# A graph layer on one core: blocks built by thirds, earlier gathers, shorter checks, zeros moved to ScalarE

## The chip, the core and the metric

The kernel runs on one core of one Trainium2 chip. A core has TensorE (PE, with its weight loads shown apart as PEld), VectorE (DVE), ScalarE (ACT), GpSimd (POOL) and SyncE (SP), each with its own queue of instructions that runs in order; they meet only at semaphores. The time is the device time of one execution, in microseconds.

## The reference, cut to what matters

```python
h = relu(layernorm(x))                                  # 12500 nodes x 128
msg = relu(h[src] @ W1a.T) @ W1b.T                      # 212500 edges, sorted by dst
agg = segment_sum(msg, dst) / max(count(dst), 1)
agg = layernorm(agg) * ln1_g + ln1_b
fx  = layernorm(h + (h - agg) * w) * ln2_g + ln2_b
out = x + relu(concat(fx, agg) @ W2a.T) @ W2b.T
```

The sum over edges commutes with `W1b`, so the kernel sums `relu(h @ W1a.T)` of the sources per destination and multiplies by `W1b` once per node.

## The kernel before, in words

**First stage.** The 12500 nodes are 98 tiles of 128 rows, handled in 14 batches of 7. Each batch is normalised, turned, multiplied by `W1a` and passed through relu; the result, the message of each node, is kept in SBUF (`x_all`) and also stored to a table in HBM (`messages`, semaphores `r_out`). Meanwhile POOL gathers 64 tiles of source rows of `x` (L506). Then DVE prepares keys from the destination numbers (`find_keys`, L989 to L1062): it subtracts bases, reduces maxima and minima into `bad`, adds twelve comparisons one after another into `bad[:, 8:9]` (L1057), each waiting for the one before, and PE sums that over partitions. The result is a flag (`flag_set`). Every engine loads it and branches: if the numbers lie in the expected ranges, the fast branch runs, which is the case here.

**The fast branch** is one schedule of ticks, written out for each engine with the same tick numbers. The 1661 tiles of 128 edges are 36 first tiles (`PRE`), then 32 periods of 50, then 25 last ones. In each period 36 tiles are *gathered* and 14 are *dense*; a tick handles one gathered tile, so a period has 36 ticks (`TICKS`), the schedule ticks 0 to 1227.

- *Gathered tiles:* POOL fetches 128 messages by index from the HBM table into one of 4 chunk buffers of 6 tiles (`gather`, L517; `got`). It waits at the first tile of chunk s until PE has used chunk s-3 less one (`chunk_used`), so it can be four chunks, 24 tiles, ahead. Two tiles in each period are not gathered: they are computed from the rows fetched in the first stage (`turn_raw`, `multiply_raw`). DVE makes the one-hot of a chunk (`ready_hot`, L1185) and its counts (`ready_counts`, L1191), PE multiplies (`add_tile`, L659), DVE adds the chunk's 64 columns to the running sums (`add_chunk`, L1199).
- *Dense tiles:* for each of the 14, DVE makes a one-hot over 128 columns for the low seven bits of the source (`low`, L1177) and a mask `R` over 12 columns for each of the 98 node tiles (L1178, `ready_block`). PE multiplies the two (`build`, L671) into PSUM, ACT copies the result into the block matrix `A` in SBUF at a column offset that it reads from a register (`take_block`, L843; the 14 offsets of a period are loaded into registers by `columns_of`, L830, just ahead of the period's first block). When all blocks of a half are in, PE multiplies `A` by the messages, split into three bf16 parts, one node tile after another (`apply`, L683, 98 in a period), into `psD`; DVE adds that up (`sum_dense`, `add_dense`, `shift`).
- *Halves:* the 98 node tiles are two halves of 50 and 48 (`HI`, `HIS`), so a period has 28 blocks. The PSUM area `psA` is one buffer of two banks: a block is two matmuls of 300 or 288 columns, one for each bank, and one copy reads both. `build` waits for `r_set` (the mask) and for `taken`, the copy of the block just before it. The masks `R` have two buffers.
- *Order within a tick on PE:* the gathered tile, the steps of the node tiles, the build, then some three applies. DVE makes a block's mask one tick ahead, at the end of its tick.
- *Node tiles:* when a destination tile is complete, 16 ticks of small steps (`node_h` to `residual`) finish it, alternating between PE, ACT and DVE. Three are finished in a period.
- *Conversion:* during the first 36 ticks ACT and DVE split the messages of each batch into three bf16 parts (`high_part`, `rest_of`, `mid_part`, `low_part`; L823, L1161, L827, L1165). The 14 first blocks of period 0 lie in these ticks too.

Zeros: POOL clears the first half of `A` ahead of the flag (L510), DVE the second half at tick 35 (L1336) and the running sums `both` right behind the flag (L1294).

Of the kernel before, what the change touches and what calls it, by code (L numbers as in the profile page):

```python
# [39 lines left out]
def gnn_kernel(nc, x, src, dst, W1a, W1b, ln1_g, ln1_b, w, ln2_g, ln2_b, W2a, W2b, out):  # L40
# [22 lines left out]
    assert all((b - a) % 2 == 0 and (b - a) // 2 * DWIN <= 512 for a, b in HIS)  # L63
# [96 lines left out]
    def build_of(b):  # L160
        return b // (2 * DN), b // DN % 2, b % DN

    NBUILD = 2 * DN * NP
    build_tick = {b: (PRE - 1) * b // DN for b in range(DN)}
    for b in range(DN, NBUILD):
        half, j = b // DN - 1, b % DN
        build_tick[b] = PRE + HALF * half + 1 + int(1.2 * j)
    build_at = {p: b for b, p in build_tick.items()}

    def applies_at(p):  # L170
        r, o = (p - PRE) // TICKS, (p - PRE) % TICKS
        if 0 <= r < NP and 2 <= o < HALF:
            i, n = o - 2, HALF - 2
            return r, range(HI * i // n, HI * (i + 1) // n)
        if 0 <= r < NP and o >= HALF:
            i, n = o - HALF, HALF
            return r, range(HI + (NT - HI) * i // n, HI + (NT - HI) * (i + 1) // n)
        return r, range(0)
# [14 lines left out]
    with ExitStack() as ctx:  # L193
# [26 lines left out]
        blocks = sb("blocks", [P, HI * STRIDE])  # L220
        A = blocks[:, :].bitcast(BF16).rearrange("p (h i c) -> p h i c", h=2, c=STRIDE)
# [7 lines left out]
        ones_hot = sb("ones_hot", [P, HI * DWIN + DN * P // 2])  # L229
        R = ones_hot[:, 0:HI * DWIN].bitcast(BF16).rearrange("p (q c) -> p q c", q=2)  # L230
        low = ones_hot[:, HI * DWIN:HI * DWIN + DN * P // 2].bitcast(BF16).rearrange("p (j c) -> p j c", j=DN)
# [15 lines left out]
        RB = HI * STRIDE - 2 * BATCH * D  # L247
# [4 lines left out]
        past = part(blocks, 4 * BATCH * D + 2 * ND, NP, DN)  # L252
        assert 4 * BATCH * D + 3 * ND <= RB
# [14 lines left out]
        bad = sb("bad", [P, 16])  # L268
# [50 lines left out]
        psA = ps[:, 2:4, :]  # L319
# [14 lines left out]
        a_zero = sem("a_zero")  # L334
# [36 lines left out]
        def _(sp):  # L371
# [76 lines left out]
            with sp.If(flag == 0):  # L448
# [3 lines left out]
                for t in range(NT):  # L452
                    if start[t] + 20 > start[late] and (t == 0 or start[t - 1] + 20 <= start[late]):
                        sp.wait_ge(applied, 2 * NP)
# [34 lines left out]
        def _(pool):  # L489
# [22 lines left out]
            for q in range(2):  # L512
                pool.wait_ge(r_out[q], 16 * (NB // 2))
            flag = pool.value_load(flag_i[0:1, 0:1], min_val=0, max_val=1)

# [4 lines left out]

            with pool.If(flag == 0):
                for s in range(NS):
                    if s >= 4:
                        pool.wait_ge(chunk_used, s - 3)
                    for k in range(chunk_tiles(s)):
                        if raw_of(s, k) is None:
                            at = chunk_first(s) + k
                            gather(s, k, idx[:, at:at + 1]).then_inc(got[s % 4][k], 16)
            with pool.Else():
                def gather_tile(j, first):  # L530
# [11 lines left out]
        def _(pe):  # L542
# [56 lines left out]
            nc.tensor.matmul(ps[0:1, 7, 0:1], ones[:, 0:1], bad[:, 8:9], start=True, stop=True).then_inc(bad_summed, 1)  # L599
# [64 lines left out]
            def build(b):  # L664
                batch, h, j = build_of(b)
                n = (HIS[h][1] - HIS[h][0]) // 2 * DWIN
                pe.wait_ge(r_set, b + 1)
                if b:
                    pe.wait_ge(taken, b)
# [5 lines left out]
            def apply(r, hi):  # L675
                h = hi >= HI
                if hi in (0, HI):
                    pe.wait_ge(taken, 2 * DN * r + DN * (h + 1))
# [6 lines left out]
                if hi in (HI - 1, NT - 1):  # L685
                    last.then_inc(applied, 1)
# [715 lines left out]
```

## Time and profile before

| | |
|---|---|
| median of 3 runs | 1729.86 us (1726.89 to 1734.82) |
| the profiled execution | 1730.5 us, of which the span of its instructions is 1728.6 us |
| PE busy | 1438.9 us (83%) |
| PEld busy | 1127.4 us (65%) |
| DVE busy | 1124.9 us (65%) |
| ACT busy | 930.6 us (54%) |
| POOL busy | 1188.0 us (69%) |
| DMA, mean over the span | 63 GB/s |

The page gives these shares over the whole span. The kernel has four stages with different limits, so a share is to be read stage by stage: the first stage up to the flag (to about 110 us), the 36 first ticks (to about 171 us), the 32 periods, and the tail of some 33 us in which the last node tiles are finished. The chain of waits, followed back from the last instruction, gives PE 54%, DVE 16% and ACT 13%. The 1.9 us between the execution's time and its span lie around the instructions.

### The profile page before, as it was taken

What the parts mean: (1) busy time and instruction counts of PE and PEld (TensorE: products, weight loads), DVE (VectorE), ACT (ScalarE), POOL (GpSimd) and SP (SyncE); (2) the same over time, 40 slices, a digit from 0 to 9 for tenths busy, and PEclk for the clock granted to TensorE, in tenths of its full rate; (3) what the DMA queues carried; (4) which work ended last, traced back from release to release, by engine and by line L of the source; (5) the groups of instructions that cost most, each with busy time, mean ns of one, the idle gap of its engine ahead of it and who ended that gap; (6) DMA issues with size and microseconds to landing.
All of it is one profiled execution on the core that took longest, in us unless ns stands there. A gap on an engine that the chain in (4) does not pass through costs nothing.

```text
span 1728.6 us, 32974 instructions
## 1 busy us (share of the span) xinstructions
PE 1438.9 (83%) x9983; PEld 1127.4 (65%) x9983; DVE 1124.9 (65%) x3947; ACT 930.6 (54%) x1993; POOL 1188.0 (69%) x1224
## 2 busy tenths in 40 slices
PE   4626888889888898888888888988888988888887
PEld 3514666667666676666676666766666766666676
DVE  5788466666666665666666666666666666666664
ACT  4825455555555555555555555555555555555542
POOL 7748777777767676667667676766666676766672
PEclk7955999999999999999999999999999999999996
DMA  8711222222222222222222222222222222222221
GB/s 220 216 28 43 53 57 62 62 61 56 60 55 59 56 58 52 55 53 59 59 53 60 56 57 56 59 53 58 53 57 57 54 58 56 59 56 56 55 57 37
DMA packets 98740, 109.31 MB, mean 63 GB/s; under 512 B 25158, under 2 KB 79162, under 8 KB 98570
## 3 DMA queue, kind: packets, MB, share of 16 engines
q0 software_dynamic: 38816, 79.57, 17.8%
q1 hardware_dynamic: 59754, 27.67, 5.8%
q8 instruction: 82, 1.34, 0.3%
q14 instruction: 88, 0.72, 0.1%
HBM read 94.33 MB, written 12.82 MB: 62 GB/s over the span
## 4 chain that ended last, share of the span: by engine, by line
PE 54%; DVE 16%; ACT 13%; issue 8%; ACTq 4%; POOL 3%; DMA 1%; DVEq 1%; SPq 0%; POOLq 0%
PE ps L683 18%; PE ps L671 16%; ACT blocks L843 9%; PE ps L659 6%; POOL gh L517 3%; ACTq L830 3%; DVE ones_hot L1178 2%; DVE gh L1185 2%; PE ps L630 2%; PE ps L612 2%; ACT nodes L853 1%; DVE nodes L1274 1%; PE ps L631 1%; DVE nodes L1227 1%; PE ps L575 1%
## 5 line engine op out<-in xcount | busy, mean ns | idle before, releaser
L517 POOL DMA_INDIRECT gh<-messages,idx x1149 | 1120.7, 975 | 492.3 <-issue 349.4
L843 ACT CAST blocks<-ps 128x600 f32 (+1 forms) x896 | 612.5, 684 | 537.3 <-PE ps L671 482.1
L683 PE MATMUL ps<-mem,blocks 128*128 128x385 bf16 x3136 | 705.5, 332 | 0.0
L671 PE MATMUL ps<-ones_hot 128*128 128x300 bf16 (+1 forms) x1792 | 383.3, 296 | 196.4 <-ACT blocks L843 121.1
L659 PEld LDWEIGHTS ps<-gh 128*128 128x128 f32 x2426 | 430.2, 199 | 88.6 <-DMA gh<-messages,idx 26.0
L659 PE MATMUL ps<-gh 128*128 128x64 f32 x2426 | 429.9, 261 | 17.1 <-DMA gh<-messages,idx 16.7
L683 PEld LDWEIGHTS ps<-mem,blocks 128*128 128x128 bf16 x3136 | 315.1, 102 | 119.2 <-issue 2.8
L1178 DVE TENSOR_SCALAR ones_hot<-iota_r,key 128x600 bf16<-128x600 f16 (+1 forms) x896 | 329.2, 373 | 16.6 <-PE ps L671 16.1
L671 PEld LDWEIGHTS ps<-ones_hot 128*128 128x128 bf16 x1792 | 133.8, 102 | 280.7 <-DVE ones_hot L1178 173.6
L1199 DVE TENSOR_TENSOR nodes<-nodes,ps 128x128 f32 x203 | 58.6, 288 | 271.5 <-PE ps L659 269.3
L1191 DVE TENSOR_REDUCE hot_sum<-gh 128x64 f32<-128x384 f32 x203 | 160.9, 793 | 0.2
L1177 DVE TENSOR_SCALAR ones_hot<-iota_l,idx 128x128 bf16<-128x128 bf16 x448 | 122.7, 274 | 24.1 <-PE ps L671 23.7
L1185 DVE TENSOR_TENSOR gh<-iota_n,key 128x384 f32<-128x384 f32 x203 | 111.3, 548 | 1.4 <-issue 1.4
L1245 DVE BATCH_NORM_STATS2 st<-ps 128x6 f32<-128x128 f32 x98 | 29.2, 298 | 84.4 <-PE ps L613 84.4
L651 PEld LDWEIGHTS ps<-hot_sum,ones 128*128 128x128 f32 x406 | 73.6, 196 | 15.9 <-DVE hot_sum L1191 2.9
L862 ACT ACTIVATE small<-small 128x1 f32<-128x1 f32 x98 | 19.9, 203 | 100.2 <-DVE small L1254 99.6
L651 PE MATMUL ps<-hot_sum,ones 128*128 128x64 f32 x406 | 69.1, 252 | 2.8 <-DVE hot_sum L1191 2.8
L866 ACT ACTIVATE nodes<-ps,vec 128x128 f32<-128x128 f32 x95 | 43.7, 460 | 36.5 <-PE ps L617 36.5
L506 POOL DMA_INDIRECT mem<-in_x_dram,idx x54 | 51.7, 958 | 16.5 <-issue 16.5
L1271 DVE RECIPROCAL small<-small 128x1 f32<-128x1 f32 x98 | 16.0, 163 | 53.6 <-ACT small L871 53.5
L853 ACT ACTIVATE nodes<-nodes,nm_all,rs_all 128x128 f32<-128x128 f32 x95 | 46.7, 492 | 2.6 <-DMA nodes<-in_x_dram 2.4
L612 PE MATMUL ps<-w_T,nodes 128*128 128x128 f32 x196 | 44.0, 307 | 3.7 <-DVE nodes L1199 1.7
(194 smaller groups left out, 1588.3 us busy)
## 6 DMA issues: line engine op xcount, KB each, us to landing
gh<-messages,idx POOLq DMA_INDIRECT x1149, 2.5
nodes<-in_x_dram SPq DMA_DIRECT2D x95, 64.0 KB
out_dram<-nodes SPq DMA_DIRECT2D x95, 64.0 KB
mem<-in_x_dram SPq DMA_DIRECT2D x13, 448.0 KB
messages<-mem SPq DMA_DIRECT2D x12, 448.0 KB, 3.6
messages<-blocks SPq DMA_DIRECT2D x2, 448.0 KB, 3.1
mem<-in_x_dram,idx POOLq DMA_INDIRECT x54
gh<-in_src_dram SPq DMA_DIRECT2D x1, 768.0 KB
```

The source lines that it names most:

```text
L517: return nc.gpsimd.indirect_dma_start(out=gat[:, s % 4, k * D:(k + 1) * D], out_offset=None, in_=table, in_offset=bass.IndirectOffsetOnAxi ...
L612: nc.tensor.matmul(pSum[q], totals, W1bT, start=True, stop=True)
L651: nc.tensor.matmul(psC[s % 2], ones[:, :], hot_sum[:, s % 4, :], start=True, stop=True)
L659: last = nc.tensor.matmul(psS[s % 2], gat[:, s % 4, k * D:(k + 1) * D], hot[:, s % 4, k, :], start=k == 0, stop=k == n - 1)
L671: last = nc.tensor.matmul(psA[:, i, 0:n], low[:, j, :], R[:, b % 2, i * n:(i + 1) * n], start=True, stop=True)
L683: last = nc.tensor.matmul(psD, A[:, int(h), hi - HIS[h][0], 0:DCOL], parts[:, hi, 0:3 * D + 1], start=hi == 0, stop=hi == NT - 1)
L843: nc.scalar.copy(A[:, h, 0:2 * n, ds(at, DWIN)].rearrange("p (b i) c -> p b i c", b=2), psA[:, :, 0:n * DWIN].rearrange("p b (i c) -> p b ...
L853: nc.scalar.activation(hn[q], xn[q], ACT.Relu, scale=rs_all[:, ds(t, 1)], bias=nm_all[:, ds(t, 1)]).then_inc(u_h, 1)
L1177: nc.vector.tensor_scalar(low[:, j, :], iota_l[:, :], key_low[:, at:at + 1], None, ALU.is_equal)
L1178: nc.vector.tensor_scalar(R[:, b % 2, 0:(hi1 - hi0) * DWIN], iota_r[:, hi0 * DWIN:hi1 * DWIN], key[:, at:at + 1], None, ALU.is_equal).then ...
L1185: nc.vector.tensor_tensor(hot[:, s % 4, 0:n, :], win.unsqueeze(1).broadcast_to([P, n, WIN]), key[:, a:a + n].unsqueeze(2).broadcast_to([P, ...
L1191: nc.vector.tensor_reduce(hot_sum[:, s % 4, :], hot[:, s % 4, 0:chunk_tiles(s), :].rearrange("p k w -> p w k"), AX.X, ALU.add).then_inc(ho ...
```

## The change

- **Thirds and two PSUM buffers.** `HI` becomes 33 and `HIS` three thirds of 33, 33 and 32 node tiles. A block has one matmul of 396 (384) columns into one bank, `psA[b % 2]`; `build` waits for the copy of the block before the last one. A period has 42 blocks, 14 for each third, spread over its 36 ticks (on six of the 36 two blocks fall). ACT makes 42 copies of a third each, and each waits explicitly for ACT's own copy before it, so that overlapping columns keep their order. `R` has three buffers. The applies of a period are spread evenly over ticks 2 to 35. A third's blocks begin one tick or more behind the last apply of the same third of the period before.
- **First gathers.** The 24 gathers of the first four chunks are issued ahead of POOL's wait for the flag, as soon as the table is stored.
- **Checks.** The twelve comparisons become two comparisons against a row of limits and one sum; two reductions over a row of 448 become reductions over 32. The limits are written by 13 small memsets at the start of DVE's queue.
- **Zeros.** POOL's memset goes; ACT writes the first 3584 columns of `blocks` and the running sums `both` ahead of the flag; DVE writes 1288 columns behind `find_places` and 1792 at tick 35.
- The first blocks of period 0 move from ticks 0 to 32 to ticks 14 to 49.

```diff
-    HI = (NT + NT // 2 % 2 + 1) // 2 // 2 * 2
-    HIS = ((0, HI), (HI, NT))
+    HI = -(-NT // 3)
+    HIS = ((0, HI), (HI, 2 * HI), (2 * HI, NT))
...
-        return b // (2 * DN), b // DN % 2, b % DN
...
+        return b // (3 * DN), b // DN % 3, b % DN
+
+    NBUILD = 3 * DN * NP
+    build_at = {}
+    for b in range(NBUILD):
+        r, h, j = build_of(b)
+        p = begins(r - 1) + 14 + TICKS // 3 * h + TICKS // 3 * j // DN
+        build_at[p] = build_at.get(p, []) + [b]
...
-        psA = ps[:, 2:4, :]
+        psA = [ps[:, 2 + q, :] for q in range(2)]
...
-            pool.wait_ge(m_r, NB)
-            nc.gpsimd.memset(blocks[:, 0:HI * STRIDE // 2], 0.0).then_inc(a_zero, 1)
-            pool.wait_ge(flag_set, 1)
...
+            for q in range(2):
+                pool.wait_ge(r_out[q], 16 * (NB // 2))
+            for s in range(4):
+                gather_chunk(s)
+            pool.wait_ge(flag_set, 1)
+            flag = pool.value_load(flag_i[0:1, 0:1], min_val=0, max_val=1)
...
-                if b:
-                    pe.wait_ge(taken, b)
-                for i in range(2):
-                    last = nc.tensor.matmul(psA[:, i, 0:n], low[:, j, :], R[:, b % 2, i * n:(i + 1) * n],
-                                            start=True, stop=True)
-                last.then_inc(built, 1)
+                if b >= 2:
+                    pe.wait_ge(taken, b - 1)
+                nc.tensor.matmul(psA[b % 2][:, 0:n], low[:, j, :], R[:, b % 3, 0:n],
+                                 start=True, stop=True).then_inc(built, 1)
...
-                    act.wait_ge(applied, 2 * batch - 1 + h)
+                    act.wait_ge(applied, 3 * batch - 2 + h)
...
+                if j:
+                    act.wait_ge(taken, b)
+                nc.scalar.copy(A[:, hi0:hi1, ds(at, DWIN)],
+                               psA[b % 2][:, 0:n].rearrange("p (i c) -> p i c", c=DWIN)).then_inc(taken, 1)
...
+            act.wait_ge(m_r, NB)
+            nc.scalar.activation(blocks[:, 0:4 * BATCH * D], ones[:, 0:1].broadcast_to([P, 4 * BATCH * D]),
+                                 ACT.Identity, scale=0.0).then_inc(a_zero, 1)
+            act.wait_ge(dst_turned, 1)
+            nc.scalar.activation(both.rearrange("p s k n -> p (s k n)"), ones[:, 0:1].broadcast_to([P, 4 * WIDTH]),
+                                 ACT.Identity, scale=0.0).then_inc(sums_set, 1)
...
+                nc.vector.tensor_tensor(hit[:, 0:9], bad[:, 0:9], limit[:, 0:9], ALU.is_ge)
+                nc.vector.tensor_tensor(hit[:, 9:13], bad[:, 9:13], limit[:, 9:13], ALU.is_lt).then_inc(prep, 1)
+                dve.wait_ge(prep, 8)
+                nc.vector.tensor_reduce(hit[:, 13:14], hit[:, 0:13], AX.X, ALU.add)
...
-                if b >= 2:
-                    dve.wait_ge(built, b - 1)
+                if b >= 3:
+                    dve.wait_ge(built, b - 2)
...
-                nc.vector.memset(both, 0.0).then_inc(sums_set, 1)
                 part_sources()
                 find_places()
+                dve.wait_ge(pos_made, 5)
+                nc.vector.memset(blocks[:, 4 * BATCH * D:RB], 0.0).then_inc(rest_zero, 1)
```

## Rows read from the trace of the kernel before

**Rows 1.** Stretches: us; busy PE, PEld, DVE, ACT, POOL (count); PEclk, DMA share, GB/s.

```profile
110.00:171.00 61.00, 33.37 (x116) 23.77 (x116) 55.01 (x105) 32.94 (x42) 49.14 (x39) 0.50 0.17 43
...
264.00:1600.00 1336.00, 1170.39 (x8285) 913.08 (x8284) 865.45 (x3075) 738.78 (x1593) 930.40 (x965) 0.98 0.22 57
```

**Rows 2.** The chain in order of time (start us, us, what): first and last long register load.

```profile
288.78 2.68 ACTq L830
...
1621.56 2.72 ACTq L830
```

**Rows 3.** Who waited for whom: us in total, times, longest us.

```profile
ACT blocks L843 <- PE ps L671: 482.1, 696, 7.6
...
DVE nodes L1199 <- PE ps L659: 269.3, 195, 3.0
PEld ps L671 <- DVE ones_hot L1178: 173.6, 309, 5.4
POOL gh L517 <- PE ps L659: 142.9, 139, 3.6
PE ps L671 <- ACT blocks L843: 121.1, 227, 2.9
...
PE ps L671 <- DVE ones_hot L1178: 61.3, 108, 5.2
...
ACT mem L823 <- DVE flag_i L1062: 24.8, 1, 24.8
```

**Rows 4.** Instructions by line and shape: count, busy us, mean ns, idle before and releaser.

```profile
L517 POOL DMA_INDIRECT gh<-messages,idx x1149 | 1120.7, 975 | 492.3 <-issue 349.4 <-PE ps L659 142.9
...
L843 ACT CAST blocks<-ps 128x600 f32 x448 | 310.9, 694 | 260.7 <-PE ps L671 209.3 <-issue 48.0
...
L1178 DVE TENSOR_SCALAR ones_hot<-iota_r,key 128x600 bf16<-128x600 f16 x448 | 171.8, 383 | 0.0
...
L858 ACT COPY nodes<-ps 128x128 f32<-128x128 f32 x95 | 25.3, 266 | 16.8 <-PE ps L608 12.1
```

**Rows 5.** PE in order of time, about two first blocks: start us, us, instructions, [idle before].

```profile
1048.96 0.33 PE L659 MATMUL ps<-gh 128*128 128x64 f32 x2
1049.13 0.42 PE L671 MATMUL ps<-ones_hot 128*128 128x300 bf16 x2
...
1052.99 0.42 PE L671 MATMUL ps<-ones_hot 128*128 128x300 bf16 x2 [2.28 <-ACT blocks L843]
...
1099.51 0.42 PE L671 MATMUL ps<-ones_hot 128*128 128x300 bf16 x2 [0.46 <-ACT blocks L843]
```

**Rows 6.** ACT in order of time, its copy at the first of these places.

```profile
1052.18 0.66 ACT L843 CAST blocks<-ps 128x600 f32 x1 [2.90 <-issue]
```

**Rows 7.** Busy time by stretch, the 3 us behind that wait of PE.

```profile
1053.00:1056.00 3.00, 3.00 (x13) 2.18 (x13) 1.60 (x8) 2.11 (x5) 1.59 (x2) 0.56 0.27 66
```

**Rows 8.** POOL in order of time: its memset, the first two gathers, two of the periods.

```profile
85.22 2.95 POOL L510 MEMSET blocks<- 128x3400 f32 x1
109.99 0.95 POOL L517 DMA_INDIRECT gh<-messages,idx  x1 [21.82 <-issue]
...
1002.09 0.94 POOL L517 DMA_INDIRECT gh<-messages,idx  x1 [0.30 <-issue]
1003.34 0.94 POOL L517 DMA_INDIRECT gh<-messages,idx  x1 [0.30 <-issue]
```

**Rows 9.** DVE in order of time: a reduction, the comparisons, two memsets.

```profile
101.94 0.81 DVE L1037 TENSOR_REDUCE bad<-ones_hot 1x1 f32<-1x651 f32 x1
...
105.59 2.29 DVE L1057 SCALAR_TENSOR_TENSOR bad<-bad 128x1 f32<-128x1 f32 x12
...
112.76 2.40 DVE L1294 MEMSET nodes<- 128x2816 f32 x1 [0.54 <-issue]
...
165.57 2.89 DVE L1336 MEMSET blocks<- 128x3400 f32 x1 [0.77 <-DVE mem L1166]
```

**Rows 10.** PE in order of time, near tick 32.

```profile
166.17 0.69 PE L659 MATMUL ps<-gh 128*128 128x64 f32 x2 [2.06 <-DMA gh<-messages,idx]
```

More of the change, by code:

```diff
@@ L58, in gnn_kernel @@
     NR0 = 10
-    HI = (NT + NT // 2 % 2 + 1) // 2 // 2 * 2
-    HIS = ((0, HI), (HI, NT))
+    HI = -(-NT // 3)
+    HIS = ((0, HI), (HI, 2 * HI), (2 * HI, NT))
     END = PRE + NP * TICKS + REST
     assert D == P and NT % BATCH == 0 and NB % 2 == 0 and 0 < REST and TAIL and EB * P >= ET
-    assert all((b - a) % 2 == 0 and (b - a) // 2 * DWIN <= 512 for a, b in HIS)
+    assert HI * DWIN <= 512
     def chunk_first(s):
@@ L160, in build_of @@
     def build_of(b):
-        return b // (2 * DN), b // DN % 2, b % DN
[L163 to L168, printed above, removed]
+        return b // (3 * DN), b // DN % 3, b % DN
[5 more added lines that the diff above has]
+        build_at[p] = build_at.get(p, []) + [b]
     def applies_at(p):
         r, o = (p - PRE) // TICKS, (p - PRE) % TICKS
[L172 to L177, printed above, removed]
+        if 0 <= r < NP and o >= 2:
+            i, n = o - 2, TICKS - 2
+            return r, range(NT * i // n, NT * (i + 1) // n)
         return r, range(0)
@@ L251, in gnn_kernel @@
         off_b = part(blocks, 4 * BATCH * D + ND, NP, DN)
-        past = part(blocks, 4 * BATCH * D + 2 * ND, NP, DN)
-        assert 4 * BATCH * D + 3 * ND <= RB
+        past = part(ones_hot, ND + NS + 1, NP, DN)
+        assert 4 * BATCH * D + 2 * ND <= RB and 2 * ND + NS + 1 <= RW + DN * P // 2
         rel = ones_hot[0:1, 0:ND + NS]
@@ L728, in _ @@
                         multiply_raw(g)
-                    if p in build_at:
-                        build(build_at[p])
+                    for b in build_at.get(p, ()):
+                        build(b)
                     r, his = applies_at(p)
@@ L970, in _ @@
             nc.vector.memset(dst_raw[:, EB - 1, :], N).then_inc(dst_pad, 1)
+            limits = (WIN, WIN, WIN, DWIN, WIDTH - WIN + 1, STRIDE - DWIN + 1, DWIN + 1, DCOL, WIDTH - P + 1, 0, 0, 0, 1)
+            for i, n in enumerate(limits):
+                nc.vector.memset(limit[:, i:i + 1], float(n))
             for r in range(NP + 1):
@@ L1335, in _ @@
                         dve.wait_ge(c_low, NB)
-                        nc.vector.memset(blocks[:, HI * STRIDE // 2:HI * STRIDE], 0.0).then_inc(a_zero, 1)
-                    if p + 1 in build_at:
-                        ready_block(build_at[p + 1])
+                        nc.vector.memset(blocks[:, RB:NT * STRIDE // 2], 0.0).then_inc(rest_zero, 1)
+                    for b in build_at.get(p + 1, ()):
+                        ready_block(b)
                     if p in convert_at:
```

110 lines of the change are left out of this document (51 added, 59 removed).

## The prediction

> **What bounds the kernel now.** I read the stretches first, to see which engine fills which stage; then the chain in order of time for the length of a period; then the waits, for what stops PE; then single instructions around those stops.
>
> From 264 to 1600 us PE is busy 1170.4 of 1336 us, 88%, and no other engine over 70% [rows 1]. The chain has a register load of ACT once in two periods at the same place; from the first such row to the last, 28 periods, it takes 1621.56 - 288.78 = 1332.78 us, so a period is 47.6 us [rows 2]. 32 of them make 1523 of 1729 us: whatever a period gains counts 32 times.
>
> What stops PE in a period is the build. Of the waits on PE, 121.1 us in 227 cases are for ACT's copy of the block before, and 61.3 us in 108 cases for DVE's mask [rows 3]. These numbers are too small: the matmuls at 1048.96 have 0.33 us on record, but the next one starts after 0.17 us [rows 5], so a stop begins some 0.16 us before the record ends. With 0.16 for each, ACT's copy stops PE for 121.1 + 227 x 0.16 = 157 us, 4.9 us a period, and the mask for 61.3 + 108 x 0.16 = 79 us, 2.5 us a period. PE without stops would need 47.6 - 7.4 = 40.2 us. ACT itself is not full: it waits 482.1 us for builds [rows 3]. The two wait for each other by turns, because there is one buffer.
>
> Second in line is POOL. It gathers 34 tiles in a period. One takes 0.94 us and 0.31 us pass to the next, 1.25 us from start to start [rows 8], and the mean of all is 0.975 us [rows 4], so 34 x 1.25 = 42.5 to 34 x (0.975 + 0.305) = 43.5 us. That it is ahead of PE shows in its 142.9 us of waiting for used chunks [rows 3], 4.5 us a period; 47.6 - 4.5 = 43.1 us is what POOL needs. This is a floor that the change doesn't move.
>
> In the first 36 ticks, 110 to 171 us, DVE is busy 55.0 of 61 us, and POOL starts its first gather only at 109.99, after 21.8 us of idle time [rows 1, 8]. Near the end of that stretch PE waits for gathers, 2.06 us before the tile at 166.17, while DVE has done its conversions by 165 us and its memset by 168.5 [rows 9, 10]. So POOL sets that end, with DVE close behind as second.
>
> **Part 1, thirds with two buffers.** PE: 42 matmuls of 396 columns in place of 56 of 288 or 300, the same 16464 columns; I count no gain. Its wait for the copy now looks back two blocks, a whole tick of over 1 us further, where a copy takes 0.69 us at 600 columns and 0.27 us at 128 [rows 4]. On a straight line through these two, a copy of 396 columns takes 0.27 + 268 x 0.00091 = 0.51 us. So in the ordinary tick the 4.9 us are gone. Two things come back.
>
> First, the register load. In every second period ACT spends 2.9 us on it ahead of the first block, and PE stops 2.28 us before the second; in the other periods 0.46 us [rows 5, 6]. New, the first two blocks share one tick and the third, a tick later, waits for the first copy: PE is exactly as far ahead as before. So the stops stay: (2.28 + 0.46 + 2 x 0.16) / 2 = 1.5 us a period. The granted clock behind the long one falls to 0.56 for 3 us [rows 7], and that stays in the 47.6 too. The bounds are 0 (ACT reaches the load earlier) and 2.4 (as long in every period); I take 1.5, since the load itself is the same.
>
> Second, DVE. Weight loads of builds waited for the mask 309 times, PE's matmuls only 108 times [rows 3]; behind some ACT stops the mask was hardly earlier. If all 309 became stops, that would be (173.6 + 309 x 0.16) / 32 = 7.0 us a period in place of 2.5, 4.5 us back; none would be 0. Most of the 201 others are weight loads that wait while PE still streams, and a mask one tick ahead is what the schedule keeps, so I take 0.5, nearer to the row of PE's own stops.
>
> DVE's own work: a mask costs 0.383 us at 600 columns [rows 4]; 42 at two thirds of the width, with a fixed share, are 42 x 0.27 = 11.3 against 28 x 0.37 = 10.4 us, 0.9 us a period on an engine that is 65% busy; it lies beside PE. ACT: 42 x 0.51 = 21.4 against 28 x 0.684 = 19.1 us, 2.3 us more, beside its 482.1 / 32 = 15 us of waiting in a period. The explicit wait for its own last copy holds node steps queued behind the copy on ACT; before, the one buffer held them in the same order. If that cover were gone, the 2.3 us would lie on the path.
>
> A period: 47.6 - 4.9 + 1.5 + 0.5 = **44.7 us**, above POOL's 43.1. With the bounds of the two returns it is 43.1 (POOL stops it) to 47.6 - 4.9 + 2.4 + 4.5 = 49.6 us. 32 x 2.9 = **93 us** gained.
>
> **Part 2, gathers in front of the branch.** POOL loses its memset, which ended at 88.2 us [rows 8]; the table's last store was over by then, so the first gather starts some 22 us earlier. 24 gathers at 1.25 us to the 61 / 39 = 1.56 us of the next stretch [rows 1] fill 30 to 37 us, past the flag. POOL is then no longer what ends the first 36 ticks; DVE is. Nobody else is queued behind the gathers on POOL.
>
> **Part 3, checks and zeros.** Twelve comparisons take 2.29 us [rows 9]; two and a sum some 0.5. A reduction over 651 on one partition takes 0.81 us [rows 9]; two over 448, one subtraction of 448 and this one shrink for together about 1.2 us. The flag comes 3 us earlier. DVE sheds the memset of 2.40 us behind it; of the 2.89 us at tick 35 about 1.5 remain, and 1.1 us are new [rows 9]. ACT's two new writes (6400 columns, some 6 us at the slope above) fall into the 24.8 us in which it waits for the flag [rows 3]; past that they would delay its first conversion one for one. The 13 small memsets lie ahead of the first input and cost nothing; if they were late, under 1 us.
>
> **Part 4, first period's blocks.** Masks of 26 thirds in place of 14 halves lie in the first 36 ticks: 26 x 0.27 - 14 x 0.383 = 1.7 us more on DVE; and 26 x 0.51 - 14 x 0.69 = 3.6 us more on ACT, of which the conversions, which go by turns between ACT and DVE near the end, may feel from 0 to all. So DVE's conversions end near 165 - 3 - 2.4 + 1.1 + 1.7 + (0 to 3.6) = 162 to 166 us. With 0.8 us of waiting and the shorter memset DVE is through at 165 to 168.5, and tick 36 begins there in place of 171: 2.5 to 6 us, taken as 4. The tail, where nodes are finished, is not touched.
>
> **Sum.** 1730.5 - 93 - 4 = **1633 us** for the profiled execution, which lies 0.6 us above the median of the three runs, so the same for the median.
>
> **Rivals.**
>
> *POOL becomes the bound.* For it: PE with no returns needs 42.7 us, less than POOL's 43.1. Against it: the register load and the mask are still there. It gives 1730.5 - 32 x 4.5 - 6 = 1580 us. The Trainium skill, "SBUF — State Buffer", section "Who interferes with whom", says that a DVE operation in a 2-port mode locks GpSimd out of SBUF, which holds up descriptors; were that so here, more masks would slow the gathers. The gathers' mean of 0.975 against 0.94 us beside 896 masks shows little of it.
>
> *DVE paces.* The mask is late wherever ACT was, half of the 4.5 us or more. A period is 46.2 to 47.6 us. For it: the 309 weight loads, and DVE's longest stretch of work (sums, shift) at each period's start. Against: DVE waits 269.3 us in total for PE's chunks [rows 3], so it has lead to spare. 1730.5 - 32 x 0.9 - 4 = 1698 us.
>
> *The second buffer brings nothing.* PE meets the next late engine at the same points, all 4.9 us come back, and only the start is faster: 1730.5 - 4 = 1726 us. The Trainium skill, "TensorE: Matmul & The Clock Gate", section "HAM oscillation — how this bites in real kernels", reports a kernel in which double buffering in PSUM gave no further gain. The row of 227 stops for the copy speaks against that here.
>
> *Slower: ACT becomes the bound.* The 42 copies, each with three semaphores and its own predecessor to wait for, take not 0.51 us but over 0.8 us from one to the next. ACT's other work in a period is (930.6 - 612.5) / 32 = 9.9 us and the load's 2.2, so it decides from (47.6 - 12.1) / 42 = 0.85 us a copy. At 0.9 a period is 49.9 us: 1730.5 + 32 x 2.3 - 4 = 1800 us. For it: a strictly serial chain of copies on one engine. Against: ACT waits 15 us a period now. The Trainium skill, "Perfetto Trace Analysis", section "Optimizing Scalar/DVE Operations", gives ScalarE a fixed cost of some 51 ns for an operation on PSUM; 14 more would be 0.7 us a period, an estimate, under the 2.3 from the rows.
>
> **How the numbers follow.** The forecast, 1597 to 1670 us: 0.55. POOL bound, 1570 to 1597: 0.15. DVE paces, 1670 to 1715: 0.18. Nothing, 1716 to 1735: 0.05. ACT bound, slower: 0.07. The range 1574 to 1695 takes in the floor and most of DVE's case. Over 0.5% (8.6 us, about what a measurement can tell): faster 0.55 + 0.15 + 0.18 and 0.01 of the case of nothing = 0.89, same 0.04, slower 0.07.
>
> **What would show it.** PE's waits for ACT's copy should fall from 227 to some 40, at the first blocks of the periods; those for the mask should stand or grow a little. POOL's waits for used chunks should shrink to about 1 us a period. The loads on the chain should lie 2 x 44.7 = 89.4 us apart. The first gather should start near 88 us, the flag near 105, the first tick of period 0 near 167 in place of 171. The forecast is wrong if ACT's idle time before copies vanishes, if the mask's waits take over, or if POOL never waits.

## The result and the profile after

The kernel after takes **1625.84 us** (median of 4 runs, 1623.82 to 1631.3), the kernel before beside it 1730.32 us (median of 4, 1726.89 to 1734.82): a ratio of **0.9405**, 95% interval 0.9376 to 0.9433. The forecast was 1633 us, with a range of 1574 to 1695 us. The profiled execution took 1631.3 us, its span is 1629.4 us, 99.2 us less than that of before. One execution of a kernel told of below, the one with the gathers behind the branch again, was slow (1934.51 us at a granted clock of 0.676 in place of some 0.95) and is left out of its median.

The engines' busy times of the kernel after, from the first part of its page:

```profile
PE 1411.9 (87%) x9535; PEld 1087.0 (67%) x9535; DVE 1193.2 (73%) x4400; ACT 983.7 (60%) x2443; POOL 1192.2 (73%) x1223
```

DVE has 68 us more to do than before and ACT 53 us more; PE's busy time is 27 us lower. No engine is close to full, except PE.

Who waited for whom in the kernel after (us in total, times, longest us), for comparison with [rows 3]:

```profile
ACT blocks L850 <- PE ps L674: 408.0, 663, 2.3
...
PEld ps L674 <- DVE ones_hot L1190: 185.0, 330, 6.5
DVE nodes L1211 <- PE ps L663: 158.5, 153, 3.3
PE ps L674 <- DVE ones_hot L1190: 80.4, 164, 6.4
...
PE ps L674 <- ACT blocks L850: 50.4, 41, 3.3
ACT blocks L850 <- issue: 48.5, 21, 3.0
POOL gh L508 <- PE ps L663: 40.9, 25, 4.3
```

PE's stops for the copy went from 227 cases to 41 and from 121.1 to 50.4 us. Its stops for the mask rose from 108 cases to 164 and from 61.3 to 80.4 us. POOL's waits for used chunks fell from 142.9 to 40.9 us: PE's pace is now close to POOL's.

The long register loads on the chain of waits, in order of time (start us, us, what), two of them with 13 others between; they answer to [rows 2]:

```profile
269.26 2.76 ACTq L832
...
1522.49 2.78 ACTq L832
```

One long load comes in two periods, so these two are 28 periods apart: (1522.49 - 269.26) / 28 = 44.76 us a period, in place of 47.6.

Where the 99.2 us of the span came from I counted from the first apply of each period (us):

| | before | after | gained |
|---|---|---|---|
| first apply of period 0 | 173.7 | 167.9 | 5.8 |
| period 0, first apply to first apply | 43.3 | 38.0 | 5.3 |
| each of the next 30 periods, mean | 47.74 | 44.91 | 2.83, in all 85 |
| from the last period's first apply to the end | 79.5 | 76.3 | 3.2 |

The last line holds a period too, so some 2.8 us of its 3.2 are of the same kind. I also counted PE's stops ahead of builds in periods 2 to 29, every gap above 0.05 us, with the 0.16 us that the prediction adds to each: for the copy 5.57 us a period before and 1.34 after, for the mask 2.52 before and 3.72 after. The period without both is 47.74 - 8.09 = 39.65 us before and 44.91 - 5.06 = 39.85 us after. So the gain of a period, 2.8 us, is that of these two stops, 8.09 - 5.06 = 3.0 us; the rest of PE's period stayed as long to within 0.2 us.

### The profile page after: what moved, and what is told of

Its sections match the earlier page's. It is cut to its first block, busy times and chain, and to the rows that moved or that the text cites. A ratio compares the mean times of both kernels' runs of the same rounds, so it can differ in the third digit from the quotient of the medians.

```text
span 1629.4 us, 34349 instructions
## 1 busy us (share of the span) xinstructions
PE 1411.9 (87%) x9535; PEld 1087.0 (67%) x9535; DVE 1193.2 (73%) x4400; ACT 983.7 (60%) x2443; POOL 1192.2 (73%) x1223
## 4 chain that ended last, share of the span: by engine, by line
PE 59%; DVE 24%; ACT 5%; issue 5%; ACTq 4%; DVEq 2%; DMA 1%; SPq 0%
PE ps L685 23%; PE ps L674 11%; PE ps L663 8%; DVE ones_hot L1190 4%; ACTq L832 3%; ACT blocks L850 3%; PE ps L634 2%; DVE hot_sum L1203 2%; DVE gh L1197 2%; PE ps L655 2%; PE ps L625 2%; PE ps L635 2%; DVE nodes L1239 1%; PE ps L639 1%; PE ps L626 1%
## 5 line engine op out<-in xcount | busy, mean ns | idle before, releaser
L850 ACT CAST blocks<-ps 128x396 f32 (+1 forms) x1344 | 683.4, 509 | 511.5 <-PE ps L674 408.0
L674 PE MATMUL ps<-ones_hot 128*128 128x396 bf16 (+1 forms) x1344 | 436.0, 339 | 138.4 <-DVE ones_hot L1190 80.4
L663 PE MATMUL ps<-gh 128*128 128x64 f32 x2426 | 423.9, 259 | 0.0
L1190 DVE TENSOR_SCALAR ones_hot<-iota_r,key 128x396 bf16<-128x396 f16 (+1 forms) x1344 | 413.2, 330 | 8.8 <-PE ps L674 6.8
L685 PEld LDWEIGHTS ps<-mem,blocks 128*128 128x128 bf16 x3136 | 310.3, 99 | 149.1 <-issue 8.8
L674 PEld LDWEIGHTS ps<-ones_hot 128*128 128x128 bf16 x1344 | 154.6, 115 | 210.1 <-DVE ones_hot L1190 185.0
L634 PE MATMUL ps<-nodes,w_T 128*128 128x128 f32 x190 | 47.5, 334 | 1.7 <-ACT nodes L882 1.5
L1294 DVE TENSOR_TENSOR nodes<-ps,nodes 128x128 f32<-128x128 f32 x95 | 27.4, 288 | 27.7 <-PE ps L639 27.1
L579 PE MATMUL ps<-w_T,blocks 128*128 128x128 f32 x196 | 28.6, 304 | 19.5 <-DVE blocks L1138 19.5
```

Source lines behind the costliest of these rows:

```text
L634: nc.tensor.matmul(pT[q], W2fT, fT[q], start=True, stop=False)
L663: last = nc.tensor.matmul(psS[s % 2], gat[:, s % 4, k * D:(k + 1) * D], hot[:, s % 4, k, :], start=k == 0, stop=k == n - 1)
L674: nc.tensor.matmul(psA[b % 2][:, 0:n], low[:, j, :], R[:, b % 3, 0:n], start=True, stop=True).then_inc(built, 1)
L685: last = nc.tensor.matmul(psD, A[:, hi, 0:DCOL], parts[:, hi, 0:3 * D + 1], start=hi == 0, stop=hi == NT - 1)
L850: nc.scalar.copy(A[:, hi0:hi1, ds(at, DWIN)], psA[b % 2][:, 0:n].rearrange("p (i c) -> p i c", c=DWIN)).then_inc(taken, 1)
L1190: nc.vector.tensor_scalar(R[:, b % 3, 0:(hi1 - hi0) * DWIN], iota_r[:, hi0 * DWIN:hi1 * DWIN], key[:, at:at + 1], None, ALU.is_equal).then ...
```

## The experiments

My theory after the result: the second buffer in PSUM removes the stops for the copy (thirds alone don't), the earlier gathers give the gain ahead of the periods, and what is left on PE's path are two places in each period, the register load and the mask behind the shift. The rivals: that the finer blocks and not the buffer made the gain; that the checks made the earlier start; that the stops that are left are harmless because something else, POOL above all, would take their place at once.

### Without the second buffer

```diff
-                if b >= 2:
-                    pe.wait_ge(taken, b - 1)
+                if b:
+                    pe.wait_ge(taken, b)
```

> The changed kernel, but each build waits for the copy of the block just before it, as in the kernel before; thirds, spread and all else stay. If the second buffer made the gain, the stops for ACT's copy come back: at least the 4.9 us a period of before, in place of the 1.3 us of the changed kernel, so a period of about 48.5 us or more and 1725 to 1760 us. If the thirds and their even spread made it, the second buffer being idle, a period stays near 45 us and the time under 1640 us.

Measured: 1946.7 us (1940.84 to 1949.82), 1.1265 times the kernel before (1.1223 to 1.1306). The direction was as expected, the size was not: thirds without the second buffer are not merely no gain, they cost 218 us. PE in order of time at a period's first blocks, with the load (start us, us, instruction, [idle before]), and the waits of this kernel:

```profile
1058.97 0.49 PE L674 MATMUL ps<-ones_hot 128*128 128x396 bf16 x1 [3.58 <-ACT blocks L850]
```

```profile
POOL gh L508 <- PE ps L663: 383.0, 168, 8.3
...
PE ps L674 <- ACT blocks L850: 272.2, 336, 3.7
...
PE ps L674 <- DVE ones_hot L1190: 45.4, 76, 6.4
```

In a period, 17.3 builds stop for the copy, 11.47 us with the 0.16 for each, where the kernel before had 9.5 such stops and 5.57 us. The load's stop is alternately long and short as before, but each is longer: some 3.6 and 1.9 us on record, a mean of 2.7, where they were 2.3 and 0.5. The period is 54.51 us. The added stops, 11.47 - 5.57 = 5.9 us, make most of the 6.8 us by which it is longer. The stops for the mask fell from 2.52 to 1.71 us, so some 1.7 us of the period are no stops; I did not split them up, but the granted clock, a mean of 0.919 over the span in place of 0.946, goes the same way. So splitting a hand-off finer, by itself, adds hand-offs, and here 17.3 of the 42 in a period cost PE a stop. With thirds, the second buffer is worth 54.51 - 44.91 = 9.6 us a period. A kernel with halves and two buffers was not run, so what the thirds, the even spread of the applies and the third mask buffer add to the second buffer stays open.

### Gathers behind the branch again, and early gathers alone

In the kernel after, the first four chunks moved back behind the flag:

```diff
-            for s in range(4):
-                gather_chunk(s)
             pool.wait_ge(flag_set, 1)
...
-                for s in range(4, NS):
-                    pool.wait_ge(chunk_used, s - 3)
+                for s in range(NS):
+                    if s >= 4:
+                        pool.wait_ge(chunk_used, s - 3)
                     gather_chunk(s)
```

> The changed kernel with the first 24 gathers put back behind the flag. If POOL's late start ended the first 36 ticks, the first apply moves back from 167.9 towards 171 to 174 us and period 0, which became 5 us shorter, grows again: 8 to 12 us in all, 1634 to 1638 us. If DVE and ACT end these ticks anyway, under 2 us.

And the early gathers as the only change of the kernel before (POOL's memset stays):

```diff
-            pool.wait_ge(flag_set, 1)
-            for q in range(2):
-                pool.wait_ge(r_out[q], 16 * (NB // 2))
...
+            for q in range(2):
+                pool.wait_ge(r_out[q], 16 * (NB // 2))
+            for s in range(4):
+                gather_chunk(s)
+            pool.wait_ge(flag_set, 1)
...
-                for s in range(NS):
...
+                for s in range(4, NS):
...
```

> The kernel before with the first 24 gathers moved ahead of the flag and nothing else. With DVE close behind POOL at the end of the first 36 ticks (168.5 against 171 us) and the copy stops still in period 0: 2 to 6 us faster than before, 1724 to 1728 us. If the gathers alone carry the gain at the start: 11 us faster, 1719 us.

Measured: the first 1634.32 us (median of 3 runs, 1632.62 to 1636.3; 0.9447, 0.9404 to 0.949), 8.5 us over the kernel after, with all its runs above the highest of that one; the second 1723.05 us against 1728.2 us of before beside it (0.9968, 0.9954 to 0.9982), 5.2 us less. Both sizes lie in what was expected. What they say of the mechanism is read together with the next run.

### The checks one after another again

```diff
-                nc.vector.tensor_tensor(hit[:, 0:9], bad[:, 0:9], limit[:, 0:9], ALU.is_ge)
-                nc.vector.tensor_tensor(hit[:, 9:13], bad[:, 9:13], limit[:, 9:13], ALU.is_lt).then_inc(prep, 1)
...
+                for n in range(13):
+                    if n:
+                        dve.wait_ge(prep, 7 + n)
+                    nc.vector.scalar_tensor_tensor(out=hit[:, 13:14], in0=bad[:, n:n + 1], scalar=float(limits[n]),
...
```

> The changed kernel with thirteen comparisons one after another in place of two and a sum. The flag comes 2 us later. If DVE ends the first 36 ticks, as forecast, the end is 1 to 2 us later, 1627 to 1628 us; if POOL or ACT does, it is unchanged.

Measured: 1628.87 us (1621.62 to 1630.83), 0.9406 (0.9367 to 0.9446). By its time the kernel can't be told from the kernel after. The trace tells more, if it is read from the right point. DVE in order of time in the kernel after: the copy of the keys with which the preparation begins, the checks, the flag:

```profile
86.96 1.89 DVE L1010 COPY key<-ps 128x1664 f32<-128x1664 f32 x1 [2.77 <-PE ps L553]
...
105.08 0.17 DVE L1068 TENSOR_TENSOR hit<-bad,limit 128x9 f32<-128x9 f32 x1
...
105.84 0.15 DVE L1074 TENSOR_SCALAR flag_i<-ps 1x1 int32<-1x1 f32 x1 [0.32 <-PE ps L603]
```

The same with the checks one after another:

```profile
85.44 1.89 DVE L1010 COPY key<-ps 128x1664 f32<-128x1664 f32 x1 [2.58 <-PE ps L553]
...
103.76 2.33 DVE L1071 SCALAR_TENSOR_TENSOR hit<-bad,hit 128x1 f32<-128x1 f32 x12
106.43 0.15 DVE L1077 TENSOR_SCALAR flag_i<-ps 1x1 int32<-1x1 f32 x1 [0.34 <-PE ps L603]
```

The flag stands at 106.43 and 105.84 us, only 0.6 us apart, but this execution began the keys 1.52 us earlier with the same instructions ahead of them: over the ten kernels that are the same up to that copy, it starts anywhere between 84.88 and 87.52 us. Times of this stretch are therefore compared from the copy of the keys on:

| us from the copy of the keys | to the flag | to the first apply |
|---|---|---|
| before | 21.98 | 87.5 |
| early gathers alone | 22.01 | 84.3 |
| all but the early gathers | 18.86 | 87.3 |
| all but the checks in three steps | 20.99 | 83.2 |
| after | 18.88 | 81.0 |

Each row is one execution. Five more kernels with the same checks have the flag at 18.87 or 18.88 us, and the two of them in the next two sections that load in pieces have the first apply at 80.96 and 80.97 us, as after; one more has the flag at 19.01. The one with the mask alone ahead of the shift has the flag at 20.13 and the first apply at 82.44 us, behind one wait of DVE for PE that is 2.94 us long in place of 1.86. So a row mostly holds to a few hundredths, but a single one can be off by some 1.3 us.

The checks in three steps bring the flag forward by 2.11 us, the 2 that were expected; the rows above show it directly, 2.33 us for twelve comparisons. And the two paths to the periods must both be shortened: the gathers alone give 3.1 us at the first apply, all the rest alone, the earlier flag and the zeros in it, 0.2 us, both together 6.5. Without the gathers POOL starts at 105.60 us and sets the end; with them DVE sets it, and the flag's 2.11 us go through to the first apply (83.2 against 81.0). Of my theory one part falls: the start is not the gathers' alone.

Behind the first apply the gathers pay once more. With them period 0 of the new schedule takes 38.0 us, without them 44.1, since POOL's lead is missing: PE waits 6.1 us for gathers in it, counted as above. In the old schedule it takes 43.8 us with them and 43.3 without: there PE stops 8.4 and 7.6 us for the copy and waits at most 0.6 us for gathers, so the lead is of little use.

### The register load in pieces, half a period early

In place of 14 values ahead of a period's first block, ACT loads 5, 5 and 4 of them behind blocks 4, 9 and 13 of the last third before:

```diff
-                        if h == 0 and j == 0:
-                            columns = columns_of(batch)
...
+                        if h == 2 and j in (4, 9, 13) and batch + 1 < NP:
+                            first = {4: 0, 9: 5, 13: 10}[j]
+                            columns[first:j + 1] = columns_of(batch + 1, first, j + 1)
```

> The changed kernel, with the 14 offsets of the next period loaded in three portions behind the blocks that use the old ones last (after the 5th, 10th and 14th block of the last third) in place of one load ahead of the next first block. If the load is what makes the 1.3 us a period of stops for ACT's copy, at most 0.4 us of it stay and a period falls by about 0.9 us or more with the clock's fall behind it: 1585 to 1600 us. If a load costs the same wherever it lies, or POOL is already the bound, no more than 10 us.

Measured: **1590.55 us** (1589.73 to 1591.14), 0.9195 (0.9167 to 0.9223), 35.3 us under the kernel after. How the load stops PE in the kernel after is to be seen on PE at the period that begins near 269 us, and on ACT at the same place (start us, us, instructions, [idle before]):

```profile
269.62 0.66 PE L685 MATMUL ps<-mem,blocks 128*128 128x385 bf16 x3
...
272.83 0.49 PE L674 MATMUL ps<-ones_hot 128*128 128x396 bf16 x1 [1.96 <-ACT blocks L850]
273.11 1.17 PE L685 MATMUL ps<-mem,blocks 128*128 128x385 bf16 x3
```

```profile
272.19 0.49 ACT L850 CAST blocks<-ps 128x396 f32 x1 [2.94 <-issue]
272.88 0.49 ACT L850 CAST blocks<-ps 128x396 f32 x1 [0.19 <-ACT blocks L850]
```

ACT stands 2.94 us in front of its first copy, waiting for nothing but its own load; PE has built two blocks and stops 1.96 us before the third, until the first buffer is free. Behind the stop three applies take 1.17 us in place of 0.66. In the kernel with the load in pieces the waits of PE are:

```profile
PE ps L674 <- DVE ones_hot L1193: 80.0, 163, 6.4
...
PE ps L674 <- ACT blocks L850: 15.5, 17, 3.3
```

The stops for the copy all but vanish, to 0.08 us a period; those for the mask stay as they were, 3.69 us. The period is 43.66 us, period 0 is 34.4 us. A new stop of 0.67 us a period has come up in a node step, where PE waits for ACT (L625): a piece of the load, 1.12 us, stands on ACT just ahead of that step's own work (L873). So the load did not get cheaper, it moved. Of the 1.25 us by which the period fell, 0.6 are the sum of these stops; the rest was not split up, but the mean granted clock rose from 0.945 to 0.958. POOL no longer waits for used chunks: between 300 and 1500 us it is 6 to 12 gathered tiles ahead of PE, where it was 14 to 18. Of the rivals, the one that says POOL takes over at once is not borne out: this much could still be gained above POOL.

### The mask ahead of the shift, and both

In the tick in which DVE adds up a period and shifts the sums, the masks of the next tick are made first:

```diff
+                                for b in build_at.get(p + 1, ()):
+                                    ready_block(b)
                                 add_dense(r)
                                 shift(r)
...
```

> The changed kernel, but in the one tick of a period in which DVE adds the dense sums and shifts, it makes the mask of the next tick ahead of these and not behind. If DVE's order makes the stop of 1.03 us before the fourth block of the last third, that stop goes and a period falls by about 1.2 us, 38 us in all: 1588 us; the next tick may give back up to a half. If DVE is short of time as a whole, the stop moves to the next blocks and the time stays within 8 us.

This in the kernel with the load in pieces:

> Both of the last two. PE then needs under 43 us a period by the sum of its stops, and POOL's 43.1 to 43.7 us should end it: POOL's waits for used chunks go to nearly 0, PE begins to wait for gathers, and the time is 1570 to 1590 us, less than the two gains added. If POOL is no bound yet, the gains add up.

Measured: alone 1616.5 us (1614.04 to 1621.69), 0.9341 (0.931 to 0.9373), 9.3 us less than after, not 38; with the load in pieces **1582.98 us** (1581.76 to 1584.54), 0.915 (0.9122 to 0.9178), 42.9 us less than after. The two gains, 35.3 and 9.3 us, nearly add, and PE waits for no gather before 1534 us: the time lies where it was expected with POOL as the bound, but POOL does not stop PE yet.

The place in the kernel after, on PE and on DVE (start us, us, instructions, [idle before]):

```profile
931.16 0.34 PE L674 MATMUL ps<-ones_hot 128*128 128x384 bf16 x1 [0.96 <-DVE ones_hot L1190]
```

```profile
929.63 0.54 DVE L1238 COPY nodes<-nodes 128x640 f32<-128x640 f32 x1
930.29 0.70 DVE L1239 MEMSET nodes<- 128x768 f32 x1
930.91 0.19 DVE L1190 TENSOR_SCALAR ones_hot<-iota_r,key 128x384 bf16<-128x384 f16 x1
```

The mask sits behind the shift's copy and memset, and PE stops 0.96 us for it; the mean at this place is 1.03 us over 27 periods, the largest of the mask's places. With the mask ahead of the shift that stop is gone, but DVE is as late one block further on, and PE stops there:

```profile
921.07 0.34 PE L674 MATMUL ps<-ones_hot 128*128 128x384 bf16 x1 [0.61 <-DVE ones_hot L1190]
```

I had expected the 1.03 us to go; the mean that comes back at the next block is 0.62 us. The expectation was wrong in that it moved one mask and not the work that delays all masks behind it: DVE's work in that tick is longer than the lead of one tick. The next runs give it two, and bear that out.

### Masks two ticks ahead, and POOL's floor

The masks get five buffers and are made two ticks ahead; then the same with the load in pieces; then the same, with one tile of each chunk of six not gathered from the fifth chunk on. This last kernel leaves these tiles out of the sums; PE multiplies the old rows in their place:

```diff
...
-                if b >= 3:
-                    dve.wait_ge(built, b - 2)
+                if b >= 5:
+                    dve.wait_ge(built, b - 4)
...
-                    for b in build_at.get(p + 1, ()):
+                    for b in build_at.get(p + 2, ()):
```

> The changed kernel with the masks made two ticks ahead, in five buffers. If the stops for the mask are a matter of when DVE makes it, the 3.7 us a period fall under 1 us; the register load's 1.3 us stay; PE then needs some 42 us and POOL's 43.5 us (34 gathers of 0.98 us and 0.30 us between) holds a period at 43.5 to 44: 1580 to 1595 us. If DVE is short of time as a whole, the stops stay and so does the time, within 8 us.

> The same with the offsets loaded in three portions. PE needs some 40.5 to 41 us a period. If POOL is the floor, a period stays at 43.4 to 43.7 us, PE waits for gathers in place of masks, and the time is 1570 to 1585 us, no more than 5 us under the 1583 us of the kernel with both earlier edits. If there is no such floor, a period falls to about 41 us and the time to 1505 to 1520 us.

```diff
-                    if raw_of(s, k) is None:
+                    if raw_of(s, k) is None and (s < 4 or k != 2):
...
```

> The same again, but from the fifth chunk on the third tile of each chunk is not gathered; PE multiplies the old rows in its place, so one gathered tile in six of the sums is left out. POOL needs 28 x 1.28 = 36 us a period. If POOL was the floor, a period falls to PE's own 40.5 to 41.5 us and the time to 1490 to 1525 us. If it was not, the period stays at 43.5 us.

Measured: 1586.81 us (1585.16 to 1588.98), 0.9185 (0.917 to 0.9201), for the masks; 1584.64 us (1583.09 to 1586.6), 0.9168 (0.9153 to 0.9183), for both; 1521.05 us (1518.42 to 1522.3), 0.8801 (0.8787 to 0.8816), with fewer gathers. All three lie in what was expected. The waits of the three kernels, in this order:

```profile
PE ps L674 <- ACT blocks L850: 79.6, 84, 3.0
...
PE ps L674 <- DVE ones_hot L1190: 17.6, 42, 3.8
PE ps L663 <- DMA gh<-messages,idx: 16.9, 29, 1.7
```

```profile
PEld ps L663 <- DMA gh<-messages,idx: 124.6, 232, 2.1
PE ps L663 <- DMA gh<-messages,idx: 48.1, 87, 1.8
...
PE ps L674 <- ACT blocks L850: 27.0, 38, 3.0
...
PE ps L674 <- DVE ones_hot L1193: 13.9, 32, 3.8
```

```profile
POOL gh L508 <- PE ps L663: 222.6, 143, 3.5
...
PE ps L674 <- ACT blocks L850: 33.8, 59, 3.0
...
PE ps L674 <- DVE ones_hot L1193: 20.1, 46, 3.8
```

With two ticks the mask's stops are 0.64 us a period, while those for the copy rise from 1.34 to 2.38. With both edits, the stops for mask and copy are 0.48 us each, and yet the kernel gains only 2.2 us over the masks alone and is no faster than the pair of the section before: PE now waits 1.95 us a period for gathers, where it waited 0.55 with the masks alone and not at all in the pair's periods. The period is 43.26 us. POOL's gathers in the periods, 264 to 1500 us, of the kernel with both (count, busy us, mean ns, idle before):

```profile
L508 POOL DMA_INDIRECT gh<-messages,idx x972 | 940.4, 967 | 296.2 <-issue 296.2
```

POOL waits for nobody there, and 34 gathers take it 34 x (940.4 + 296.2) / 972 = 43.3 us. The last run shows that this is POOL and not something that only looks like it: with about a sixth fewer gathers the period is 41.51 us, PE no longer waits for them, and POOL waits 222.6 / 32 = 7.0 us a period for PE.

Of the kernels that compute everything, the one with the load in pieces and the mask ahead of the shift has the lowest median, 1582.98 us, but it can't be told from the one with masks two ticks ahead and the load in pieces, 1584.64 us. Its period, 43.3 us, is as long as POOL's own time; POOL's lead shrinks from some 9 gathered tiles at 300 us to 5 at 1500 us, and the end comes 18.0 us behind the last gather's, where it is 26.4 us in the kernel after and 27.4 in the one before.

## Why the prediction was right, and where not

**What bounds the kernel: right.** The stops ahead of builds were the part of the period that could go: the period's gain is their difference, and PE's other 39.7 us moved by 0.2. POOL's floor of 43.1 us (42.5 to 43.5) stands in the last runs as 43.3 us, which is what 34 gathers at 1.27 us each come to. The other way to it, 47.6 - 4.5, came close by luck: it takes the whole gaps of 139 waits for POOL's waiting, also the 0.30 us that pass between two gathers anyway [rows 3, 8].

**The copy's stops: right, and by the second buffer.** Forecast were 4.9 us a period gone and about 40 cases left, at the first blocks of the periods; 41 were left. That the count agrees is in part luck: 25 of them lie at the third block of a period, 11 ahead of the first apply and 5 elsewhere. The first experiment shows that the buffer does it: without it the stops double. The copy of 396 columns was put at 0.51 us from a straight line through two rows [rows 4], and the mask at 0.27 us:

```profile
L850 ACT CAST blocks<-ps 128x396 f32 x896 | 459.0, 512 | 351.2 <-PE ps L674 261.4 <-issue 48.5 <-ACT blocks L850 39.0
...
L1190 DVE TENSOR_SCALAR ones_hot<-iota_r,key 128x396 bf16<-128x396 f16 x896 | 280.9, 331 | 6.6 <-PE ps L674 4.6
```

The copy takes 0.512 us. The **mask takes 0.331 us and not 0.27**: this term was mis-sized, because I took it from one row, 0.383 us at 600 columns, and guessed the fixed share too small. All masks keep DVE busy for 413.2 us (329.2 before), 12.9 us a period in place of 10.3: 2.6 us more, where 0.9 were forecast. DVE's busy time rose by 68 us in all. It mostly lies beside PE as forecast, but it belongs with the next point.

**The two returns.** For the register load 1.5 us a period were forecast, from the rows that show it alternately long and short; it is 1.34 us, of which 1.23 at the third block of the period, where it was argued to be: with two buffers and two blocks in the first tick, PE is no further ahead there than before. The mask's stops were to come back by 0.5 us; they came back by 3.72 - 2.52 = 1.2 us, within the bounds of 0 to 4.5. The place was named only in the rival (the sums and the shift); why more of the waits became stops of PE than I took is not shown. The load's part was right, the mask's was mis-sized by 0.7 us, and the copy's stops were larger than the grouped waits gave (5.57, not 4.9 us: those leave out the shortest), which made up for it: a period of 44.91 where 44.7 was forecast.

**The gathers: right in place, too small in sum.** The first gather was forecast near 88 us and starts at 89.06, when the table's last store has landed, which the prediction took as over by then:

```profile
89.06 0.94 POOL L508 DMA_INDIRECT gh<-messages,idx  x1 [3.67 <-DMA messages<-blocks]
```

The first apply:

```profile
167.92 0.85 PE L685 MATMUL ps<-mem,blocks 128*128 128x385 bf16 x2
```

It comes 5.8 us earlier on the span's scale and 6.5 from the copy of the keys, where 4 (2.5 to 6) were forecast for the start of tick 36: within the bounds on the one scale, just past them on the other. That POOL is no longer what ends the first ticks, and DVE is, was right. Missing in the sum is period 0: POOL's lead, with the second buffer, took 5.3 us off it, where it was counted with 2.9 as any other. The sum of the prediction, 93 + 4 = 97 us, stands against 104.5 us between the medians and 99.2 us in the spans, which can be split: 85 + 2.8 + 5.3 = 93 of the periods, 5.8 ahead of them and 0.4 behind. That the 93 agree so well is partly luck, since a period gained a little less than forecast and period 0 more.

**Checks and zeros: right.** Forecast was a flag 3 us earlier, 1.8 of it from the comparisons (2.29 us against 0.5) and 1.2 from the reductions. Counted from the copy of the keys it is 21.98 - 18.88 = 3.1 us earlier, 2.1 of it from the checks and 1.0 from the rest. ACT's writes of zeros were to lie in its wait for the flag, and do:

```profile
85.13 3.19 ACT L910 ACTIVATE blocks<-ones 128x3584 f32<-128x3584 f32 x1
88.21 2.55 ACT L913 ACTIVATE nodes<-ones 128x2816 f32<-128x2816 f32 x1
106.99 1.78 ACT L825 CAST mem<-mem 128x896 bf16<-128x896 f32 x2 [16.23 <-DVE flag_i L1074]
```

They take 5.7 us (some 6 forecast), and 16.23 us of idle time remain behind them. DVE's part of the conversions was to end at 162 to 166 us; it ends at 163.1, and the shorter memset follows:

```profile
163.92 1.55 DVE L1349 MEMSET blocks<- 128x1792 f32 x1 [0.32 <-issue]
```

It took 1.55 us where 1.5 were forecast.

**The rivals.** *POOL becomes the bound* (1580 us) was not the case, but it lies right behind: POOL still waits 40.9 / 32 = 1.3 us a period, where about 1 was forecast, and once load and mask are mended it holds the kernel at 1585 us. The gathers' mean is 0.981 us beside 1344 masks and 0.975 beside 896 masks. The rule of the Trainium skill, "SBUF — State Buffer", section "Who interferes with whom", by which a DVE operation in a 2-port mode would lock GpSimd out, shows hardly any effect in these two numbers; whether the masks run in such a mode no run here shows. *DVE paces* (1698 us): its mechanism is there, at 1.2 us a period. *The second buffer brings nothing* (1726 us): refuted, the buffer is worth 9.6 us a period. The kernel in which double buffering in PSUM gave no further gain, of which the Trainium skill, "TensorE: Matmul & The Clock Gate", section "HAM oscillation — how this bites in real kernels", reports, is another case than this one. *ACT becomes the bound*: copies that follow each other directly start 0.69 us apart (272.19 and 272.88 above, 0.49 us of work and 0.19 of waiting for the copy before), under the 0.85 us from which it would have decided.

## What to carry to other kernels

Where two engines stop each other by turns, look at how many hand-offs a period has and how far ahead the writer may be: the kernel with finer blocks and one buffer took 12.65% longer than the kernel before, and the same kernel with the second buffer 6% less. In this kernel the buffer removed the short stops; what was left stood at single places of the period (a register load, a long job of one engine), and moving one job out of the way only helped by as much as the next one was not late too. Before such places are mended, work out the next engine's own time for a period, here POOL's 43.3 us: it tells where mending stops paying.

## What the runs showed of the hardware

- **A load of 14 registers costs ACT 1.23 or 3.03 us**, by turns from one period to the next, in the kernel after; the periods alternate between means of 46.4 and 43.4 us with it (49.0 and 46.4 before). In three pieces the same 14 values cost 2.6 us in every period, more than 2.1, the mean of the two, but at places where they stop PE for 0.67 us a period in place of 1.34. Why the load in one piece alternates is not shown. The loads of the kernel after and of the kernel with the load in pieces (ns: least, median, most):

```profile
L832 ACTq TENSOR_LOAD <-off_i x32: 1213/2131/3054, 126.7 to 1522.2; - x32
```

```profile
L832 ACTq TENSOR_LOAD <-off_i x94: 318/1113/1252, 127.2 to 1483.1; - x94
```

- **A gather's time hardly depends on what runs beside it.** Its mean over the span is 975 ns before, 981 after and 982 in the kernel with masks two ticks ahead and the load in pieces; in the periods of the last it is 967, with 0.30 us between two, and this rate became the floor of the period.
- **The same first stage takes up to 2.6 us more or less from one execution to another**: the copy of the keys starts between 84.88 and 87.52 us behind the same instructions. A difference of 2 us at the start is read from a point behind this, or not at all.
- **The clock goes down behind a long stop.** Stretches of the kernel after (us; busy PE, PEld, DVE, ACT, POOL with counts; granted clock, DMA share, GB/s): the first ticks and the periods, to be held against [rows 1], and the 2.9 us behind the stop of 1.96 us, against [rows 7]:

```profile
110.00:166.00 56.00, 27.40 (x111) 23.12 (x111) 51.18 (x112) 35.58 (x52) 45.95 (x34) 0.50 0.14 40
270.00:1500.00 1230.00, 1128.71 (x7738) 858.99 (x7737) 910.96 (x3405) 764.25 (x1946) 908.29 (x939) 0.98 0.22 60
273.10:276.00 2.90, 2.90 (x12) 2.15 (x11) 0.97 (x4) 1.11 (x4) 2.00 (x3) 0.50 0.20 51
```

Behind the stop the granted clock is 0.50, TensorE's lower level of 1.2 GHz, and three applies take 1.17 us in place of 0.66: such a stop costs more than its own length. The mean over the span is 0.919 in the kernel without the second buffer, 0.945 after and 0.965 in the kernel with both the masks two ticks ahead and the load in pieces. In the periods PE is busy 92% in place of 88%; in the first ticks, where DVE is busy 91%, the clock stays at 0.50, as before.
